# Cache copies and the last index head's sums go into the first attention, two index heads and a group's weight products into the stage ahead

### Which function is being tuned?

```python
x = x + 0.5 * ffn_lora(layernorm(x))            # one joint 512x512 weight, and a bias
# first attention: latents, an indexer of 16 heads, top-128 of its scores, 32 heads
iq = (h @ idx_wq_w).reshape(b, s, IDX_H, IDX_D); ik = h @ idx_wk_w
iw = h @ idx_weights_w * IDX_H ** (-0.5)
idx_scores = einsum('bqn,bnqk->bqk', iw, relu(einsum('bqnd,bkd->bnqk', iq, ik))) * IDX_D ** (-0.5)
mask = topk_mask(idx_scores, 128) & causal
out = softmax(where(mask, q_nope @ k_nope + rope(q_pe) @ rope(k_pe), -inf)) @ v
x = x + out @ o_w
...
# second layer: NF4 weights are dequantised; its attention reads chosen cache blocks
k_sel = k_cache[block_idx].reshape(-1, NKV, HD); v_sel = v_cache[block_idx].reshape(-1, NKV, HD)
```

### What does the change do?

The bias is loaded in the setup and kept. The cache copies move from `ffn0` to the attention's SyncE, behind the load of group 1. The weights of index heads 0 and 1 are loaded and split in the latents stage. The last index head's relu and sums, the selection and a dequantisation block's preparation move behind the start of the attention. There the order of ScalarE's work on the first queries is another. Each group's weight products stand before the last weighting of the group ahead.

```diff
-def latents(c, norm, spare, projection):
+def latents(c, norm, spare, projection, weights):
 ...
+            @block.sync
+            def _(sp):
+                for n in range(2):
+                    weights.load(sp, n, n)
+
+            @block.gpsimd
+            def _(pool):
+                pool.sem_inc(weights.lo, 2)
+                for n in range(2):
+                    weights.low(pool, n, n)
 ...
                 sums(act, TT - 1)
+                for n in range(2):
+                    weights.high(act, n, 0)
                 act.wait_ge(ms_ready, 1)
 ...
+class HeadWeights:
 ...
+    def load(self, sp, n, par):
+        sp.dma_start(self.raw[:, par, :, :], self.c.ins["idx_wq"].rearrange("(k p) n -> p k n", p=P)
+                     [:, :, bass.ds(n * IDX_D, IDX_D)]).then_inc(self.loaded[par], 16)
+
+    def high(self, act, par, nth):
+        act.wait_ge(self.loaded[par], nth * 16 + 16)
+        self.c.nc.scalar.activation(self.wh[:, par, :, :], self.raw[:, par, :, :], ACT.Copy).then_inc(self.hi, 1)
+
+    def low(self, pool, n, par):
+        pool.wait_ge(self.hi, n + 1)
+        self.c.nc.gpsimd.tensor_tensor(self.wl[:, par, :, :], self.raw[:, par, :, :], f32(self.wh[:, par, :, :]), ALU.subtract
+                                       ).then_inc(self.lo, 1)
 ...
 # indexer
-                relu_of(IDX_H - 1, 1)
-                adds(IDX_H - 1, 1)
-                beside.prepare(dve, NF_BESIDE, 1)
-                beside.pool_scale(pool, NF_BESIDE, 1)
-                pool.wait_ge(summed, IDX_H * B + 2 * B)
-                nc.gpsimd.affine_select(out=work[:, :, :], in_=score[:, :, :], compare_op=ALU.is_ge, fill=NEG,
 ...
 # attention0: SyncE
                     opening.load(sp, g)
+                    if g == 1:
+                        gathering(sp)
 # attention0: GpSimd, ahead of the first queries
+                    pool.wait_ge(swap_made, 7)
+                    topk.select(pool)
+                    beside.pool_scale(pool, 0, 1)
+                    pool.wait_ge(c.dequant.v_ready, beside.part(0, 1) + 2)
 # attention0: TensorE
+                    if first:
+                        absorb(0)
+                    else:
                         for t in range(EARLY):
                             output(g - 1, t)
 ...
+                    if g + 1 < NG0:
+                        absorb(g + 1)
                     weigh(g, NU - 1)
 # attention0: ScalarE
                 act.sem_inc(exped, 8)
+                topk.last_relu(act)
 ...
+                        plain(0)
+                        plain(1)
+                        for k in range(NQ):
+                            swapped(k)
+                            if k:
+                                q_high(k - 1)
+                            beside.scalar_planes(act, g, product_planes(k) if k < 7 else fill_planes[:2])
+                            if k + 2 < NQ:
+                                plain(k + 2)
 # attention0: VectorE
-                        topk.vector(dve, lambda r: weights() if r == 1 else
+                        topk.last_adds(dve)
+                        topk.vector(dve, lambda r: weights() if r == 1 else beside.prepare(dve, g, 1) if r == 0 else
                                     beside.vector_planes(dve, g, range(14, 15)) if r == 12 else None)
```

More of the change, by code:

```diff
@@ L270, in setup @@
                                                       c.sem("su_mm"))
-        summed, w_hi, w_lo = c.sem("su_summed"), c.sem("su_w_hi"), c.sem("su_w_lo")
+        summed, w_hi, w_lo, bias_loaded = c.sem("su_summed"), c.sem("su_w_hi"), c.sem("su_w_lo"), c.sem("su_bias")
         x_loaded = [c.sem(f"su_x{i}") for i in range(HALF)]
@@ L288, in _ @@
                     two(i)
+                sp.dma_start(c.bias[:, :], c.ins["bias"].partition_broadcast(P)).then_inc(bias_loaded, 16)
             @block.gpsimd
@@ L328, in _ @@
                     sums(t)
+                dve.wait_ge(bias_loaded, 16)
             @block.scalar
@@ L599, in ffn0 @@
         sb = lambda n, s, d=F32: ctx.enter_context(nc.sbuf_tensor(f"{name}_{n}", s, d))
-        bias, bias_loaded = sb("bias", [P, D]), c.sem(f"{name}_bias_loaded")
-        job = beside(ctx)
+        bias, job = c.bias, beside(ctx)
         with nc.Block() as block:
@@ L605, in _ @@
             def _(sp):
-                sp.dma_start(bias[:, :], c.ins["bias"].partition_broadcast(P)).then_inc(bias_loaded, 16)
                 job.sync(sp)
@@ L645, in after @@
                     dve.wait_ge(norm.z_ready, t + 1)
-                    dve.wait_ge(bias_loaded, 16)
                     nc.vector.scalar_tensor_tensor(c.X[:, t, :], bias[:, :], 0.5, c.X[:, t, :],
@@ L897, in beside @@
     def beside(self, ctx):
-        self.gathering = gather(self.c, ctx)
         return self
@@ L908, in sync @@
         sp.dma_start(self.sin[:, :, :], c.ins["key_sin"].rearrange("(h p) n -> p h n", p=P)).then_inc(self.tables, 16)
-        self.gathering(sp)
         sp.wait_ge(self.stored, 16)
@@ L957, in latents @@
                                             projection.sin, projection.tables)
-        pj, junk, ss = spare.place("lt_pj", 0, [P, TT, PROJ]), sb("junk", [P, Q_RANK]), sb("ss", [P, 2, TT])
+        pj, junk, ss = spare.place("lt_pj", 0, [P, TT, PROJ]), spare.place("lt_junk", TT * PROJ, [P, Q_RANK]), sb("ss", [P, 2, TT])
         tmp, u, rot = sb("tmp", [P, 5, 2 * TT]), sb("u", [P, 2, 512]), sb("rot", [P, 2, 2, ROPE])
@@ L1079, in _, with __init__ @@
                 nc.vector.tensor_tensor(c.VL[:, :, :], c.V[:, :, :], f32(c.VH[:, :, :]), ALU.subtract).then_inc(v_hi, 1)
+class HeadWeights:
+    def __init__(self, c, ctx):
+        self.c = c
+        sb = lambda n, s, d=F32: ctx.enter_context(c.nc.sbuf_tensor(f"ix_{n}", s, d))
+        self.raw = sb("raw", [P, 2, KT, IDX_D])
+        self.wh, self.wl = sb("wh", [P, 2, KT, IDX_D], F32R), sb("wl", [P, 2, KT, IDX_D], F32R)
+        self.loaded = [c.sem("ix_loaded0"), c.sem("ix_loaded1")]
+        self.hi, self.lo = c.sem("ix_w_hi"), c.sem("ix_w_lo")
+    def load(self, sp, n, par):
[8 more added lines that the diff above has]
+                                       ).then_inc(self.lo, 1)
 class TopK:
@@ L1090, in __init__ @@
                                             (("same", 0), ("score", 2 * T), ("work", 3 * T)))
+        self.relu = spare.place("ix_relu1", T, [P, B, S])
         self.max8 = ctx.enter_context(c.nc.sbuf_tensor("ix_max8", [P, B, 8], F32))
@@ L1135, in sync, with indexer @@
         self.load(sp, 0)
-def indexer(c, topk, opening):
+def indexer(c, topk, opening, weights):
     nc = c.nc
@@ L1147, in indexer @@
         sem = lambda n: c.sem(f"ix_{n}")
-        raw = sb("raw", [P, 2, KT, IDX_D])
-        wh, wl = sb("wh", [P, 2, KT, IDX_D], F32R), sb("wl", [P, 2, KT, IDX_D], F32R)
+        wh, wl = weights.wh, weights.wl
         qh, ql = sb("qh", [P, 2, B * P], F32R), sb("ql", [P, 2, B * P], F32R)
-        relu = sb("relu", [P, 2, B, S])
+        relu = (sb("relu", [P, B, S]), topk.relu)
         score, work, base, masked = topk.score, topk.work, topk.base, topk.masked
-        loaded = [sem("loaded0"), sem("loaded1")]
@@ L1154, in indexer @@
-        w_hi, w_lo, q_done, q_hi, q_lo = ( sem("w_hi"), sem("w_lo"), sem("q"), sem("q_hi"),
-                                                  sem("q_lo"))
+        w_lo, q_done, q_hi, q_lo = weights.lo, sem("q"), sem("q_hi"), sem("q_lo")
         scored, relued, summed = sem("scored"), sem("relu"), sem("summed")
         beside = Beside(c.dequant, 0, lambda k: k % c.dequant.STEPS % 3 == 0, 0, (7, 6, 7))
[L1160 to L1165, removed]
@@ L1167, in indexer, with relu_of, adds @@
         edges = (0, 8, 15, 23, 30, 38, 45, 45, 45)
         planes_at = lambda slot: range(edges[slot], edges[slot + 1])
+        def relu_of(act, n, par):
+            act.wait_ge(scored, n + 3)
+            act.wait_ge(summed, n * B + 1)
+            nc.scalar.activation(relu[par][:, :, :].rearrange("p b s -> p (b s)"), c.banks(2 + 2 * par, 2), ACT.Relu
+                                 ).then_inc(relued, 1)
+        def adds(dve, n, par):
+            dve.wait_ge(relued, n + 3)
+            for b in range(B):
+                dve.wait_ge(summed, n * B + (B + 1 + b))
+                nc.vector.scalar_tensor_tensor(score[:, b, :], relu[par][:, b, :],
+                                               c.IW[:, 2 * b + 1, bass.ds(n, 1)], score[:, b, :],
+                                               ALU.mult, ALU.add).then_inc(summed, 1)
@@ L1170, in indexer, with select @@
+        def select(pool):
+            pool.wait_ge(summed, IDX_H * B + 2 * B)
+            nc.gpsimd.affine_select(out=work[:, :, :], in_=score[:, :, :], compare_op=ALU.is_ge, fill=NEG,
+                                    base=P, pattern=[[0, B], [-1, S]], channel_multiplier=1).then_inc(base, 1)
+        topk.last_relu, topk.last_adds = lambda act: relu_of(act, IDX_H - 1, 1), lambda dve: adds(dve, IDX_H - 1, 1)
+        topk.select = select
         with nc.Block() as block:
```

(62 more changed lines are left out.)

### What does the profiler show before the change?

One profiled execution on the slowest core, in us unless ns is written; L12 is line 12 of the kernel. 1 busy time (PEld: TensorE's weight loads), 2 busy tenths in 40 slices (PEclk: granted clock), 3 DMA queues, 4 the chain that ended last, 5 costly groups with the idle time before them and its releaser, 6 DMA issues. The chain is left out here.

```text
span 2566.8 us, 38348 instructions
## 1 busy us (share of the span) xinstructions
PE 2350.3 (92%) x13466; PEld 1948.2 (76%) x13466; DVE 1532.0 (60%) x3006; ACT 1203.6 (47%) x2533; POOL 864.2 (34%) x991
## 2 busy tenths in 40 slices
PE   5589689989988987998999999999999999998999
PEld 3466356667666766886888898989898888987787
DVE  6456867766776667432566666666656566666421
ACT  1345356556665662322554554545454544544311
POOL 1022445443544440012353525353443525321000
PEclk8699899999999998999999999999999999999999
DMA  4022011101111013101001010101001010001200
GB/s 146 17 79 92 17 54 54 50 17 58 50 55 49 22 38 101 39 26 46 5 9 42 9 42 9 42 9 38 13 1 42 9 42 9 9 9 50 87 17 17
DMA packets 63682, 97.66 MB, mean 38 GB/s; under 512 B 6923, under 2 KB 35339, under 8 KB 61963
## 3 DMA queue, kind: packets, MB, share of 16 engines
q1 hardware_dynamic: 53706, 77.45, 9.3%
q10 hardware_dynamic: 9792, 17.83, 2.2%
HBM read 83.46 MB, written 15.99 MB: 39 GB/s over the span
## 5 line engine op out<-in xcount | busy, mean ns | idle before, releaser
L2189 POOL TENSOR_SCALAR a_prob<-a_prob,a_rec 128x768 f32<-128x768 f32 x256 | 232.5, 908 | 587.1 <-DVE a_rec L2459 587.1
L2353 ACT ACTIVATE a_ph<-psum 128x768 fp32r<-128x768 f32 x256 | 207.8, 812 | 430.9 <-PE psum L2230 430.9
L2464 DVE TENSOR_TENSOR a_pl<-psum,a_ph 128x768 fp32r<-128x768 f32 x256 | 245.0, 957 | 116.7 <-ACT a_ph L2353 116.3
L2453 DVE TENSOR_REDUCE a_nmax<-psum 128x1 f32<-128x768 f32 x256 | 244.3, 954 | 55.0 <-PE psum L87 53.8
L87 PE MATMUL psum<-a_ph,a_vh 128*128 128x256 f32 x768 | 234.5, 305 | 10.5 <-DVE a_ol L2470 9.6
L2346 ACT ACTIVATE a_prob<-psum,a_nmax 128x768 f32<-128x768 f32 x256 | 229.7, 897 | 17.7 <-DVE a_nmax L2453 17.5
L87 PE MATMUL psum<-a_ph,a_vl 128*128 128x256 f32 x768 | 216.8, 282 | 0.0
L87 PE MATMUL psum<-a_pl,a_vh 128*128 128x256 f32 x768 | 216.8, 282 | 0.0
L2230 PE MATMUL psum<-ident,a_prob 128*128 128x128 f32 x1536 | 211.0, 273 | 5.4 <-DVE a_pl L2464 2.8
L2230 PEld LDWEIGHTS psum<-ident,a_prob 128*128 128x128 f32 x1536 | 178.7, 140 | 22.9 <-issue 10.7
L87 PE MATMUL psum<-a_kh,a_qh 128*128 128x384 f32 x512 | 173.6, 339 | 1.4 <-DVE a_ql L2478 1.4
(11 more groups left out here) (297 smaller groups left out, 6396.4 us busy)
## 6 DMA issues: line engine op xcount, KB each, us to landing
a_raw<-in_group SPq DMA_DIRECT2D x8, 2048.0 KB, 9.7
a_raw<-in_group SPq DMA_DIRECT2D x8, 1536.0 KB, 7.6
g_wl<-dequantised SPq DMA_DIRECT2D x22, 512.0 KB, 3.6
dq_v<-in_nf ACTq DMA_DIRECT2D x35, 256.0 KB, 2.8
dequantised<-dq_turned ACTq DMA_DIRECT2D x33, 256.0 KB, 2.1
a_raw_o<-in_wo SPq DMA_DIRECT2D x16, 512.0 KB, 3.6
ix_raw<-in_idx_wq SPq DMA_DIRECT2D x16, 256.0 KB, 2.8
g_wl<-dequantised SPq DMA_DIRECT2D x44, 48.0 KB, 2.6
```

Of the source, the lines that this page charges most:

```text
L2189: nc.gpsimd.tensor_scalar(prob[:, v % 2, :], prob[:, v % 2, :], rec[:, v % 2:v % 2 + 1], 1.0, ALU.mult, ALU.mult).then_inc(normed, 1)
L2353: nc.scalar.activation(key_tiles(ph[:, (v // 2) % 2, :, (v % 2) * P:(v % 2 + 1) * P]), turned_banks, ACT.Copy).then_inc(pt_hi, 1)
L2453: nc.vector.tensor_reduce(nmax[:, s:s + 1], c.psum[:, 2 * s:2 * s + 2, 0:HK], mybir.AxisListType.XY, ALU.max, negate=True).then_inc(maxed, 1)
L2464: nc.vector.tensor_tensor(key_tiles(pl[:, m, :, cols]), turned_banks, f32(key_tiles(ph[:, m, :, cols])), ALU.subtract).then_inc(pt_lo, 1)
```

### How long did it take before?

| what | value |
|---|---|
| time, median of 3 (lowest to highest) | 2566.42 us (2566.06 to 2567.48) |
| the profiled execution: its time, its span | 2568.57 us, 2566.8 us |
| TensorE matmul (PE) busy | 2350.3 us, 92% |
| VectorE (DVE) busy | 1532.0 us, 60% |
| ScalarE (ACT) busy | 1203.6 us, 47% |
| GpSimd (POOL) busy | 864.2 us, 34% |
| mean granted TensorE clock | 0.969 |

### What happened to the run time?

The kernel now needs 1.3% less time.

The changed kernel takes 2532.76 us (median of three, 2531.77 to 2533.98) against 2566.42 us, 33.7 us less; the ratio is 0.9869 with a 95% interval of 0.9855 to 0.9882. The prediction was 2527 us, in a range of 2516 to 2540.

The account below looks back on a forecast made before the run. Four stages run one behind the other, each ending only when all engines are done, and TensorE waits at those boundaries; gains of 17.9 + 1.5 + 5 + 4.5 + 10.5 = 39 us give 2527 us, between 2516 and 2540.

Parts of the forecast that it names:

- Main cause: End of first feed-forward part: moving the cache copies ends VectorE's 18.74 us idle, less a 0.8 us boundary; gain 17.9 us.
- The copies are free beside the attention: Attention: SyncE is idle between loads, so the moved cache copies are hidden there.
- The strongest way against the forecast: Attention: copies, some 40 us of SyncE, delay group 2's weights and dequantisation transfers; 2575 us; chance of slower 0.02.
- Two index heads prepared a stage earlier: Indexer start: first head's product starts about 6 us earlier, two ScalarE copies cost 1 us; gain 5 us.
- The last head's sums behind the boundary: Attention's beginning: last head's relu, sums and selection only move behind the boundary; about no gain.
- The bias: Bias, now loaded earlier, claimed to give perhaps 1.5 us.
- The first queries: Attention's beginning: GpSimd's eight query parts, seven times 0.8 us is 5.6; top-k lets about 4.5 us through.
- The groups' weight products: Each group's end: weight products put into TensorE's 2.02 us wait give about 1.5 us, seven times: 10.5 us.

### Why was the prediction right in direction and range, and 6 us too low?

**Main cause, right.** More than half of the 33.7 us comes from the cache copies. In the kernel before, all engines waited at the end of the first feed-forward part for SyncE to finish copying chosen cache blocks, VectorE for 18.74 us; after the change it waits 0.32 us there, 18.4 us less. With that move alone made in the kernel before, the time fell from 2567.9 to 2548.7 us; with it alone undone in the changed kernel, it rose from 2532.8 to 2548.9 us. The prediction said 17.9 us, as it left 0.8 us for the boundary between the stages where 0.32 us remained.

**The copies are free beside the attention, right.** The strongest way against the forecast was that they would hold up loads there, at 2575 us. They raise the DMA traffic from 30 to 133 GB/s in the 28 us behind the first exponential, and from there to group 1's first query product it takes 48.61 us with and without them. Group 2's weights are loaded 39 us after the last copy is issued, so they are not held up either.

**Two index heads prepared a stage earlier, right in the sum, partly by luck.** The forecast was 5 us: 6 us less from the latents' end to the first index product, less 1 us for two more ScalarE copies ahead of the square root. The traces show 8.67 to 2.86 us, 5.81 us, and latents that are 0.82 us longer. The ScalarE copies alone cost more than the forecast 1 us: where the latents begin without the long wait, they take 51.75 and 51.95 us without these two copies (the kernel before with the cache copies moved, the changed kernel with the heads put back) and 53.48 with them, 1.6 us. The kernel before had 0.7 to 0.9 us of slower latents behind its long wait, which hides half of it: that part of the gain belongs to the cache copies, and without it the heads give 4.2 us. Not seen was where the 5.81 comes from: with the heads put back in the indexer, but their loads issued 0.29 us ahead of the dequantisation's instead of 0.04 us behind them, the product came after 6.82 us. About 1.85 us was to be had there, probably most of it by the order of the loads.

**The last head's sums behind the boundary: no gain, right.** From the first index product to the first query product it is 149.51 us before and 149.23 after. No run undid this move alone. But with ScalarE's old order of the first queries put back, it takes 203.25 us from the first index product to the first exponential, and in the kernel before 203.70, so little can have been gained or lost by it.

**The bias, mis-sized.** The prediction gave 1.5 us for loading it earlier, and no row for it. In the kernel before, VectorE does wait for it:

```profile
27.82 0.69 DVE L647 SCALAR_TENSOR_TENSOR X<-f_bias,X 128x512 f32<-128x512 f32 x1 [2.83 <-DMA f_bias<-in_bias]
```

The step that failed is to count such a wait as time to be won. The feed-forward part begins with TensorE's products, and ScalarE and VectorE follow them; with the bias loaded early VectorE waits 3.17 us for ScalarE, and ScalarE 5.02 us for TensorE, one step later. With the bias loaded late again the part took 32.29 us, with it early 32.24. The wait was off the path.

**The first queries, mis-sized.** GpSimd works through the eight parts of the first queries one after another. The prediction took the seven steps between them at 5.76 us, saved 0.8 us in each, 5.6 us, and let 4.5 us through, the rest being held back by the top-k on VectorE. The path through GpSimd was the right one: ScalarE still waits for GpSimd's last part before the first exponentials. The top-k holds nothing back: its mask is done at 305.74 us, 2.5 us ahead of GpSimd's last part. In the changed kernel the last steps read:

```profile
302.55 2.06 DVE L1149 TENSOR_TENSOR ix_same<-ix_score,ix_work 128x1024 f32<-128x1024 f32 x1
304.64 1.10 DVE L1152 TENSOR_SCALAR mask<-ix_same 128x1024 bf16<-128x1024 f32 x1
...
298.86 0.73 POOL L1489 TENSOR_TENSOR a_ql<-a_qf,a_qh 128x256 fp32r<-128x256 f32 x1 [0.31 <-ACT a_qh L1722]
303.60 1.59 POOL L1489 TENSOR_TENSOR a_ql<-a_qf,a_qh 128x256 fp32r<-128x256 f32 x1
305.27 1.60 POOL L1502 TENSOR_TENSOR a_sw<-a_sw,a_sinq 64x512 f32<-64x512 f32 x1
...
308.33 0.42 ACT L1722 ACTIVATE a_qh<-a_qf 128x256 fp32r<-128x256 f32 x1 [4.98 <-POOL a_qf L1505]
```

Four of the seven steps saved 0.8 us each. The first became 0.7 us longer (5.79 to 6.51), since ScalarE's rounding of the first part now stands behind the third part's copy and the second swap, and GpSimd waited 1.83 us for it. The last two saved 0.17 and 0.50 us: they had not both been 5.76 us long (5.15 and 6.10), and in both kernels GpSimd's last operations take longer while VectorE makes the mask (up to 2.13 us before and 1.60 us after, where such an operation takes 1.27). The seven steps went from 40.08 to 36.97 us, and 2.8 us reached the first exponential. With ScalarE's old order alone put back the kernel took 2535.3 us, 2.5 us more.

**The groups' weight products, a little too large.** The prediction put them into TensorE's wait of 2.02 us before each group's last weighting and counted 1.5 us, seven times, 10.5 us. With the products alone put back the wait of 2.02 us returned and the groups lay 81.73 us apart instead of 80.49; seven boundaries gave 8.8 us. The products are hidden whole: the old wait went from 2.02 to 0.29 us, 1.73 us less. The step that failed is that the sum left out what comes behind them: 0.48 us came back as a new wait, for VectorE's split of the same weights, and 1.24 us a group was left. The rows of the changed kernel:

```profile
838.44 0.39 ACT L1781 ACTIVATE a_oh<-psum 128x256 fp32r<-128x256 f32 x1 [3.03 <-PE psum L1607]
841.17 0.42 DVE L1838 TENSOR_TENSOR a_w1l<-psum,a_w1h 128x256 fp32r<-128x256 f32 x1 [1.89 <-ACT a_w2t L1716]
842.55 0.42 DVE L1840 TENSOR_TENSOR a_w<-a_raw,a_w2t 64x256 fp32r<-64x256 f32 x1
```

ScalarE and VectorE begin the split only behind the last weighting: ScalarE first waits 3.03 us for that weighting's sums, though the products are done at 836.7 us, and VectorE follows it from 841.17 us and ends at 842.97. TensorE has finished its output tiles 0.48 us before it can go on. No run has tried the split ahead of those sums.

Together, for the cache copies, the bias, the index heads, the last head's sums, the first queries and the weight products: 18.4 + 0.2 + 5.0 + 0.3 + 2.8 + 8.8 is 35.5 us by the traces against 39.4 forecast, which the prediction rounded to 39. The 0.2 us is only how much earlier the feed-forward part ends in the changed kernel's trace; the traces of the other kernels have that end between 54.1 and 55.1 us, so it is not shown to be the bias's. Of the missing 3.9 us, 1.3 is the bias, 1.7 each the queries and the groups, and the copies and the last head's sums gave 0.8 more than forecast. The 1.8 us between these 35.5 and the 33.7 of the medians are not settled: 0.87 us of it lies behind group 7's first query product, where the changed kernel's trace is longer though the change alters nothing, and executions of one kernel differ by as much.

### What carries over to other kernels?

Look first at what the last engine to leave a stage was doing there: 18.74 us behind DRAM-to-DRAM copies that nothing needed before the second layer was worth more than all the finer reordering, and cost nothing at its new place. A wait on an engine that follows another's products is not a gain until it has been asked what that other engine does meanwhile; taking away the bias wait of 2.8 us gained nothing that the traces show. Filling a wait with work that others depend on shifts their work too: count what then becomes the last to arrive.

### What was not expected of the hardware?

GpSimd and VectorE slowed each other. A GpSimd subtraction of 128x256 took 0.73 us as a rule and 1.59 us while VectorE compared two 128x1024 tiles (rows above). In the feed-forward part, while GpSimd split the projection weights, two of VectorE's operations on four elements a partition took 1.11 us where one like them takes 0.16 us just after. The timeline of the changed kernel:

```profile
30.88 5.08 POOL L917 TENSOR_TENSOR lt_wl<-lt_w,lt_wh 128x464 fp32r<-128x464 f32 x4 [13.98 <-ACT lt_wh L912]
33.14 0.17 DVE L250 RECIPROCAL f_tmp<-f_tmp 128x4 f32<-128x4 f32 x1
33.72 1.11 DVE L254 TENSOR_TENSOR f_tmp<-f_tmp 128x4 f32<-128x4 f32 x1
34.87 1.11 DVE L256 TENSOR_SCALAR f_tmp<-f_tmp 128x4 f32<-128x4 f32 x1
36.02 0.16 DVE L258 TENSOR_TENSOR f_tmp<-f_tmp 128x4 f32<-128x4 f32 x1
```

The Trainium skill, page "Trainium Architecture — The Big Picture", section "What this means for kernel authors", says that among the engines only VectorE and GpSimd share a pair of ports, and that it is held as an exclusive lock. The trace agrees as far as these two go: each lasts almost as long as one of GpSimd's four (5.08 us, 1.27 each), seven times 0.16 us. The reciprocal at 33.14 us ran in 0.17 us beside the same GpSimd work, so not every operation is held up; what tells them apart is not shown here.

The second surprise was the latents' own length. In the kernel before TensorE was idle for 21 us ahead of them, and the granted clock of 13 us from 0.5 us behind their start is 0.70, a mixture of the two levels, 1.2 and 2.4 GHz; with the copies alone moved the idle time is 2.9 us, the clock there is 0.77, and the latents take 51.75 us instead of 52.66. The windows of the kernel before and of the one with the copies moved (the clock is the third number from the end):

```profile
75.00:88.00 13.00, 12.44 (x50) 10.71 (x49) 5.13 (x14) 4.62 (x15) 0.00 (x0) 0.70 0.00 1
```

```profile
56.17:69.17 13.00, 12.44 (x56) 10.75 (x55) 5.49 (x14) 5.07 (x16) 0.00 (x0) 0.77 0.00 1
```

The other traces go the same way. In the five kernels whose latents hold the two ScalarE copies of the index heads, the same 13 us have a clock of 0.79, 0.77, 0.75, 0.74 and 0.73, and the latents take 53.32, 53.48, 53.66, 53.75 and 53.99 us; the last is the one with the long wait. So the wait for the cache copies cost 0.5 to 0.9 us more than its own length in these single executions, which no row of idle time shows. The clock varies without a long wait too, and that it is the whole cause is not shown.
